# Bias, differences and residual of the expert outputs with one input in PSUM, 11 places at a time

**Trace summary.** One profiled execution on the slowest core, in us unless ns is written; L12 is line 12 of the kernel. 1 busy time (PEld: TensorE's weight loads), 2 busy tenths in 40 slices (PEclk: granted clock), 3 DMA queues, 4 the chain that ended last, 5 costly groups with the idle time before them and its releaser, 6 DMA issues.

```text
span 587.5 us, 7988 instructions
## 1 busy us (share of the span) xinstructions
PE 336.8 (57%) x2188; PEld 261.3 (44%) x2188; DVE 487.9 (83%) x1578; ACT 244.9 (42%) x604; POOL 359.1 (61%) x551
## 2 busy tenths in 40 slices
PE   0586998846747585608789999988687300000000
PEld 0581347845647585608655655757466300000000
DVE  3997879789999989997778999999995689434886
ACT  0122011042777767657622325977894200000332
POOL 3080000399999999950037777777776778777720
PEclk9999555857959596958855555766696555555555
DMA  9600000030000000001143322222121494112111
GB/s 258 128 12 1 0 1 2 3 143 2 0 2 1 1 2 1 2 1 34 42 138 51 47 42 42 31 31 36 20 39 21 78 271 114 8 10 63 11 42 36
DMA packets 39146, 25.93 MB, mean 44 GB/s; under 512 B 33130, under 2 KB 37179, under 8 KB 37815
## 3 DMA queue, kind: packets, MB, share of 16 engines
q1 hardware_dynamic: 31047, 22.68, 14.5%
q0 software_dynamic: 6304, 2.43, 5.1%
q10 hardware_dynamic: 1744, 0.25, 0.3%
HBM read 13.99 MB, written 11.35 MB: 43 GB/s over the span
## 4 chain that ended last, share of the span: by engine, by line
POOL 33%; DVE 27%; PE 15%; issue 13%; DVEq 4%; ACT 4%; DMA 2%; POOLq 1%; ACTq 0%; SPq 0%
POOL late L915 28%; DVE oh L1224 6%; POOL key L998 5%; PE wide L1961 4%; DVE xc L890 3%; DVE s L887 2%; DVE key L1073 2%; DVE u L900 2%; PE bank L754 2%; DVE s L894 2%; DVE key L1069 2%; PE wide L737 1%; DMA late<-in_edge_index 1%; PE wide L721 1%; ACT sq L712 1%
## 5 line engine op out<-in xcount | busy, mean ns | idle before, releaser
L915 POOL DMA_INDIRECT late<-node_tab,srci x164 | 166.0, 1012 | 95.4 <-issue 95.4
L649 PEld LDWEIGHTS wide<-w,oh 128*128 128x128 f32 x264 | 51.7, 291 | 46.7 <-issue 33.8
L938 POOL TENSOR_SCALAR spread_room<-spread_room,key 128x128 f16<-128x128 f16 x160 | 70.1, 460 | 1.6 <-issue 1.6
L935 POOL TENSOR_SCALAR late<-spread_room,key 128x128 f16<-128x128 f16 x160 | 69.9, 459 | 2.0 <-issue 2.0
L555 ACT ACTIVATE spread_room<-wlin,iota 128x160 bf16<-128x160 bf16 x198 | 64.6, 420 | 0.0
L721 PE MATMUL wide<-eye,u 128*128 128x128 f32 x112 | 23.7, 395 | 66.2 <-DVE u L900 60.6
L649 PE MATMUL wide<-w,oh 128*128 128x64 f32 x264 | 57.9, 389 | 6.4 <-ACT oh L688 6.4
L640 PE MATMUL wide<-uT,w 64*128 64x512 f32 (+1 forms) x72 | 57.6, 924 | 0.0
L721 PEld LDWEIGHTS wide<-eye,u 128*128 128x128 f32 x112 | 21.0, 212 | 68.3 <-DVE u L900 55.9
L1224 DVE SCALAR_TENSOR_TENSOR oh<-iota,late,bank 128x128 f16<-128x128 f32 x160 | 43.7, 334 | 0.0
L921 POOL TENSOR_SCALAR key<-tabs 128x160 f32<-128x160 f32 x1 | 0.3, 324 | 68.2 <-PE bank L766 68.2
(11 more groups left out here) (356 smaller groups left out, 914.2 us busy)
## 6 DMA issues: line engine op xcount, KB each, us to landing
spread_room<-ye_tab SPq DMA_DIRECT2D x4, 1056.0 KB, 11.3
ye_tab<-oh SPq DMA_DIRECT2D x64, 64.0 KB
late<-node_tab,srci POOLq DMA_INDIRECT x164, 4.0
spread_room<-in_x SPq DMA_DIRECT2D x4, 576.0 KB, 10.5
late<-in_edge_index SPq DMA_DIRECT2D x2, 1024.0 KB, 6.5
tab_save<-tabs SPq DMA_DIRECT2D x1, 2048.0 KB, 6.3
scan_tab<-late SPq DMA_DIRECT2D x1, 1536.0 KB, 6.0
h<-h_tab SPq DMA_DIRECT2D x1, 1056.0 KB, 8.0
```

Of the source, the lines that this page charges most:

```text
L649: last = pe.matmul(wide[:, (2 + b) * 512 + H * r4:(2 + b) * 512 + H * r4 + H], hidT[:, b, P * r4:P * r4 + P], w2[:, e, :], start=True, sto ...
L915: pool.indirect_dma_start(gath[:, l, :], None, node_tab, bass.IndirectOffsetOnAxis(ap=srci[:, l:l + 1], axis=0)).then_inc(signal, 16)
L935: pool.tensor_scalar(lo_rows_[:, j, :], hi_rows[:, j, :], klo[:, c + j:c + j + 1], 0.0, ALU.mult, ALU.add)
L938: pool.tensor_scalar(hi_rows[:, j, :], hi_rows[:, j, :], khi[:, c + j:c + j + 1], 0.0, ALU.mult, ALU.add)
```

**Old kernel.**

| what | value |
|---|---|
| median of three runs | 591.41 us |
| profiled execution, its own time | 589.42 us |
| span of its trace | 587.5 us |
| busy: VectorE (DVE), GpSimd (POOL) | 487.9 us (83%), 359.1 us (61%) |
| chain that ended last: GpSimd, VectorE | 33%, 27% of the span |
| of it the gathers of line 915 alone | 28% |
| the eight gathers of line 915 issued from 487.05 us to 504.18 us | 2,140 ns each |
| the eleven of line 915 behind them | 943 ns each |

**Reference program.**

```python
a_src = (h * att_src).sum(-1); a_dst = (h * att_dst).sum(-1)
e = leaky_relu(a_src[src] + a_dst[dst], negative_slope=0.2)
alpha = exp(e - segment_max(e, dst)[dst]) / segment_sum(...)
agg = segment_sum(h[src] * alpha[:, :, None], dst) + b_gat
scores = layernorm(agg, ln_gamma, ln_beta).reshape(M, HEADS, EXPERTS).mean(1)
topk_s, topk_i = top_k(scores, 2)
w = softmax(topk_s)
out = 0
for ei in range(4):
    g = where(topk_i == ei, w, 0.0).sum(-1)
    hh = gelu(x @ W1[ei] + b1[ei])
    out = out + g[..., None] * (hh @ W2[ei] + b2[ei])
return h + out
```

**Modification.** The four biases are first copied into PSUM (`bank6`). The biased outputs of expert 0 are written to PSUM (`wide`) instead of back to `ye`. The other experts add their bias from PSUM, and the differences and the residual read expert 0 from PSUM. Every instruction but the copy goes over 11 places, 704 values per partition, where it went over 33; there are 25 instructions instead of 8.

```diff
--- before.py
+++ after.py
@@ -456,6 +456,7 @@
         REST = NODES - FULL * SLOTS
         PART_OF = [slice(UPPER, SLOTS), slice(0, UPPER), slice(0, SLOTS)]
         HALVES = [slice(0, 16), slice(16, SLOTS)]
+        THIRDS = [slice(k, k + SLOTS // 3) for k in range(0, SLOTS, SLOTS // 3)]
         EIGHTS = [slice(k, min(k + 8, SLOTS)) for k in range(0, SLOTS, 8)]
         MAGIC = 12582912.0
         PREP_STEPS = 14
@@ -1324,13 +1325,21 @@
         def fold_experts(v):
 
 
-            for e in range(EXPERTS):
-                v.tensor_tensor(ye[:, e], ye[:, e], mid(b2r[:, e, :], SLOTS), ALU.add)
-            v.drain()
+            bias = bank6[:, 256:512].rearrange("p (e h) -> p e h", e=EXPERTS)
+            first = wide[:, 0:SLOTS * H].rearrange("p (s h) -> p s h", h=H)
+            v.tensor_copy(bias, b2r[:, :, :])
+            v.drain()
+            for a in THIRDS:
+                v.tensor_tensor(first[:, a], ye[:, 0, a], mid(bias[:, 0, :], SLOTS // 3), ALU.add)
             for e in range(1, EXPERTS):
-                v.tensor_tensor(ye[:, e], ye[:, e], ye[:, 0], ALU.subtract)
-            v.drain()
-            v.tensor_tensor(ye[:, 0], ye[:, 0], h0[:, :, :], ALU.add)
+                for a in THIRDS:
+                    v.tensor_tensor(ye[:, e, a], ye[:, e, a], mid(bias[:, e, :], SLOTS // 3), ALU.add)
+            v.drain()
+            for e in range(1, EXPERTS):
+                for a in THIRDS:
+                    v.tensor_tensor(ye[:, e, a], ye[:, e, a], first[:, a], ALU.subtract)
+            for a in THIRDS:
+                v.tensor_tensor(ye[:, 0, a], first[:, a], h0[:, a, :], ALU.add)
             v.drain()
 
         def combine(v, i):
```

**Forecast.** GpSimd's back-to-back indirect gathers were taken to set the pace to the end. Eight at 1.25 us take 10.0 us instead of 19.56, bringing the chain about 9.5 us earlier: 582.0 us, between 579.5 and 586.5 us.

**After the run.** Run time went down by 1.7%.

The changed kernel takes 582.62 us (median of four runs, 582.35 to 582.97) against 592.53 us before (now the median of four runs, 591.25 to 594.57): the ratio is 0.9828, with a 95% interval of 0.9802 to 0.9854. That is 9.9 us less. The prediction was 582.0 us, faster.

A forecast was written before the change was run, and what follows sets the result against it.

The forecast's parts named there:

- VectorE's work is off the path, but slows the gathers that are on it.: Bias, difference and residual work: VectorE idles 17.00 us after it, but eight gathers beside it need 19.56 us.
- One gather per VectorE instruction, ending shortly after it ends.: Gathers beside the bias, difference and residual work: eight in 19.56 us, beside two-SBUF-input instructions of about 2.3 us each.
- 1.7 us and 587.5 us for that case: Same work, if PSUM inputs did not free gathers: shorter instructions alone give about 1.7 us per gather, near 587.5 us.
- Beside an instruction that reads PSUM a gather is undisturbed.: Gathers beside the changed work: 0.94 us plus 0.30 us each, as beside the predicated copy; eight take 10.0 us.
- The size of the new instructions.: VectorE's 24 instructions of 704 elements: 0.85 to 0.9 us each, 21 to 22 us in all, ending near 509 us.
- The slower outcome that it named: VectorE's 704-element instructions take 1.6 us, work ends near 525.5 us, holding up the scan: 594.5 us; slower had 0.03.
- What was too narrow.: Gathers beside VectorE's work: they seem to wait only for instructions with two SBUF inputs; the changed ones have one.

**Why the prediction was right.**

**The main cause.** Before the change, VectorE's eight instructions with both inputs in SBUF held GpSimd's indirect gathers back: eight gathers took 19.56 us (from a start at 487.05 us to the start behind them at 506.61 us) where undisturbed ones take 10.0 us at 1.25 us each. GpSimd's gathers are the chain that ends the kernel, so this cost 9.5 us. With one input in PSUM the gathers take 945 ns on average beside the same work, and the kernel is 9.9 us faster (8.7 to 11.7 us by the interval of the ratio). It is the move of one input to PSUM that does it: with one input in PSUM and the long instructions of before, the kernel took 580.94 us against 590.4 us on the same chip, a ratio of 0.9831, that of the whole change (0.9828) within the intervals.

**"VectorE's work is off the path, but slows the gathers that are on it."** This held. With the work left out altogether the kernel took 582.38 us, a ratio of 0.9858 (0.9826 to 0.9891) to the kernel before on the same chip, no better than the 0.9828 (0.9802 to 0.9854) of the changed kernel. The shares of busy time alone would have misled: VectorE is busy 83% of the span, but behind this work it waited 17.00 us. Cutting this work's own time would have won nothing of itself; the changed work is even longer, 19.9 us (493.58 to 513.48) where it was 18.6 us.

**"One gather per VectorE instruction, ending shortly after it ends."** The timeline before pointed at the cause:

```profile
490.41 1.96 POOL L915 DMA_INDIRECT late<-node_tab,srci  x1 [0.30 <-issue]
492.68 1.97 POOL L915 DMA_INDIRECT late<-node_tab,srci  x1 [0.30 <-issue]
494.94 1.96 POOL L915 DMA_INDIRECT late<-node_tab,srci  x1 [0.30 <-issue]
...
503.13 2.36 DVE L1333 TENSOR_TENSOR spread_room<-spread_room,h 128x2112 f32<-128x2112 f32 x1
504.18 2.12 POOL L915 DMA_INDIRECT late<-node_tab,srci  x1 [0.30 <-issue]
```

The gathers are 2.27 us apart beside instructions that start 2.27 us apart (the first four, of 2.35 us each, take 9.16 us); such a lock step is not a general slowdown. Each gather ends 0.81 to 0.83 us after an instruction does: the last of VectorE's ends at 505.49 us, the gather beside it at 506.30 us. With the instructions cut to 11 places but all inputs in SBUF, the lock step went to one gather per two instructions, 1.60 us apart, and the kernel took 585.97 us. The prediction had 1.7 us and 587.5 us for that case. The same wait shows beside an instruction that the change does not touch, the addition with which VectorE begins its first scan (two inputs in SBUF). In the run with one input in PSUM and the long instructions, a gather that began 0.20 us into it took 2.06 us, and ended 0.83 us after it:

```profile
466.59 1.43 DVE L1589 TENSOR_TENSOR late<-late 128x512 f32<-128x512 f32 x1 [0.41 <-DMA late<-node_tab,srci]
466.79 2.06 POOL L916 DMA_INDIRECT late<-node_tab,srci  x1 [0.30 <-issue]
```

**"Beside an instruction that reads PSUM a gather is undisturbed."** The prediction took this from another instruction, a predicated copy with one tensor in SBUF and one in PSUM, beside which a gather took 0.94 us. That was a step from one kind of instruction to another, and no row before showed that it would hold; it did, for addition and subtraction: 945 ns. The Trainium skill, page "SBUF — State Buffer", section "Who interferes with whom", says that a VectorE instruction with two SBUF inputs contends with a GpSimd instruction that reads SBUF, and that one with at most one SBUF input does not unless it runs in a two-port mode. The 2,140 ns of a gather before and the 945 ns after agree with that.

**The size of the new instructions.** They were estimated at 0.85 to 0.9 us each from 1,224 ns for 1,024 elements, the whole at 21 to 22 us. An instruction took 881 ns, but instructions overlap and start 0.81 us apart, so that the whole took 19.9 us. The prediction had the work end near 509 us and the rows land near 513 us, 4 us later; in the trace VectorE waited 4.39 us. This closeness is luck: in the profiled execution VectorE's first scan had waited 7.89 us for its rows, so that the work began 6.65 us later than before, at 493.58 us. In the run with the long instructions and one input in PSUM it began at 487.31 us, and VectorE waited 9.52 us:

```profile
515.70 0.80 DVE L1589 TENSOR_TENSOR late<-late 128x256 f32<-128x256 f32 x1 [9.52 <-DMA late<-node_tab,srci]
```

The slower outcome that it named, 1.6 us per instruction and a late scan, did not come.

**What was too narrow.** The prediction said that gathers seem to wait only for instructions with two SBUF inputs. With this work replaced by eight tensor_scalar instructions with one input each, in SBUF, a gather took 4.40 us, and one execution took 594.93 us. The forecast did not rest on that word, since the changed instructions read PSUM. But whoever had replaced the additions by such single-input instructions in SBUF to free the gathers would have lost time. Whether PSUM helps because only one input is left in SBUF, or for another reason, these runs do not separate, since the single-input instructions were another operation.

**What to carry to other kernels.**

When GpSimd issues indirect gathers on the path, look at the gathers' durations beside each VectorE instruction, also where VectorE is idle afterwards: a lock step of one gather per instruction is a wait, and here one input in PSUM that was free at that time took it away without making VectorE faster. Where no PSUM is free, shorter instructions may win a part; here they won about half of it. A single input in SBUF was no way out: the tensor_scalar instructions measured here held the gathers back the most.

**What the runs showed of the hardware that was not expected.**

Beside f32 tensor_scalar instructions of 4,224 elements in SBUF (2.36 us each, back to back), a gather took 4.40 us and ended at about the end of the second instruction to end after it had begun: the gather that began at 492.08 us ended at 492.08 + 4.40 = 496.48 us, and the fourth of the eight instructions ended at about 487.02 + 4 x 2.34 = 496.38 us. Beside two-input tensor_tensor instructions of about the same length a gather took about 1.97 us, and ended 0.81 to 0.83 us after the first instruction to end. One reading is that a gather must get past such a tensor_scalar instruction twice, and past a tensor_tensor instruction once; no run here tests it further. The Trainium skill, on the same page and in the same section, says that tensor_scalar can enter a two-port mode and then contend with GpSimd for the port pair that they share. That the gathers stood still agrees, and the 4.40 us is this case's number for it; no row names the mode.

The 33 bf16 tensor_scalar instructions near 381 us, some 0.12 us each, let gathers pass undisturbed in two of the six traces (0.94 to 0.95 us) and held one for nearly their whole 4.02 us in another (3.85 us). What decides between the two was not tried. As the gathers there follow each other up to the end, it may move the end by up to 2.9 us from one execution to another (an estimate from 3.85 and 0.94 us). So one trace of each kernel, with spans 6.4 us apart, would have told too little of a change whose medians differ by 9.9 us.
